# A network's third expert mixture on one Trainium2 core: 16 routed experts run on sorted tiles of rows

### Which function is being tuned?

```python
def _L3_ffn_ref(x, wa, rg, rgb, rw1, rb1, rw2, rb2, sg, sgb, sw1, sb1, sw2, sb2):
    B, S, D, F, E, SH, K = (2, 256, 256, 128, 16, 2, 2)
    def _experts_all(x, g, gb, w1, b1, w2, b2):
        y = jax.nn.gelu(jnp.einsum('bsd,edf->bsef', x, g) + gb, approximate=False)
        y = y * (jnp.einsum('bsd,edf->bsef', x, w1) + b1)
        return jnp.einsum('bsef,efd->bsed', y, w2) + b2
    aff = jax.nn.sigmoid(jnp.einsum('bsd,de->bse', x, wa))
    topk_p, topk_i = jax.lax.top_k(aff, K)
    topk_p = topk_p / jnp.sum(topk_p, axis=-1, keepdims=True)
    combine = jnp.sum(jax.nn.one_hot(topk_i, E, dtype=x.dtype) * topk_p[..., None], axis=2)
    routed = jnp.einsum('bsed,bse->bsd', _experts_all(x, rg, rgb, rw1, rb1, rw2, rb2), combine)
    shared = jnp.sum(_experts_all(x, sg, sgb, sw1, sb1, sw2, sb2), axis=2)
    return x + shared + routed
...
    x = x + jnp.tanh(g_xattn[3]) * _L3_xattn_ref(_layernorm(x, axis=-1), ...)
    x = x + jnp.tanh(g_ffn[3]) * _L3_ffn_ref(_layernorm(x, axis=-1), ...)
```

### What does the change do?

The dense mixture keeps only the two shared experts (4 items). For the routed ones a running count of the choices, made with matmuls of ones and of a triangle (`ranks`), gives each token's place in a list that is sorted by expert and in which each expert begins at a new tile of 128 rows (`places`). GpSimd scatters the normed rows to `rows_in` in memory with 16 indirect DMAs of 128 rows of 1 KB, which was filled with zeros during the attention. 31 tiles then run one after another: the weights of the tile's expert (read from the list by a register) and its rows are loaded, the rows are turned, gate, up, GELU, product and second product follow in plain fp32 without a split, and the result goes to `rows_out`. GpSimd gathers each token's two rows with 16 indirect DMAs, VectorE adds them with their weights, and only then both halves of the output are stored. The weights, biases included, are now one array. The part of the norm that falls to tokens 512 to 767 is turned within the attention's last steps.

```diff
-L3F = Ffn("l3f", 3, 18, 128, 1, ACT.Gelu, True, (8, 32, 32))
+L3F = Ffn("l3f", 3, 2, 128, 1, ACT.Gelu, True, (8, 32, 32))
...
+ROUTED, CHOICES = 16, 2
+TILES = (NTOK * CHOICES + ROUTED * (P - 1)) // P
+TILE_RING = 7
...
@@ SyncE
+            def routed_tiles():
+                def weights(j):
+                    if j >= TILE_RING:
+                        sp.wait_ge(fs["l3f"]["y_ready"], YR + j - TILE_RING + 1)
+                    e = sp.value_load(tile_e[0:1, j:j + 1], min_val=0, max_val=ROUTED - 1)
+                    sp.dma_start(tile_w[j % TILE_RING][:, :], T["l3f_w"][bass.ds(e, 1)].rearrange("e p n -> p (e n)"))\
+                        .then_inc(tile_loaded(j)[0], 16)
+                def rows(j):
+                    sp.dma_start(tile_x[j % TILE_RING][:, :], rows_in[j * P:(j + 1) * P, :])\
+                        .then_inc(tile_loaded(j)[0], 16)
+                sp.wait_ge(place_ready, 2)
+                for j in range(TILE_RING):
+                    weights(j)
+                sp.wait_ge(placed, 16 * CHOICES * NT)
+                for j in range(TILE_RING):
+                    rows(j)
+                for j in range(TILE_RING, TILES):
+                    weights(j)
+                    rows(j)
...
+                if b == 2 * B - 2:
+                    sp.wait_ge(const_ready, 8)
+                    sp.dma_start(rows_in.rearrange("(j p) d -> p j d", p=P),
+                                 zero_rows[:, :].unsqueeze(1).to_broadcast([P, TILES, D])).then_inc(zeroed, 16)
...
@@ GpSimd
+            pool.wait_ge(place_ready, 1)
+            pool.wait_ge(zeroed, 16)
+            for t in range(NT):
+                for k in range(CHOICES):
+                    pool.indirect_dma_start(rows_in[:, :], bass.IndirectOffsetOnAxis(ap=place[:, k, t:t + 1], axis=0),
+                                            h_near[:, t, :], None).then_inc(placed, 16)
+            for j in range(TILES - 4, TILES):
+                pool.wait_ge(*tile_stored(j))
+            for t in range(NT):
+                for k in range(CHOICES):
+                    pool.indirect_dma_start(got[t * CHOICES + k][:, :], None, rows_out[:, :],
+                                            bass.IndirectOffsetOnAxis(ap=place[:, k, t:t + 1], axis=0))\
+                        .then_inc(got_in[t // 2], 16)
...
@@ TensorE
+            def tile_turn(j):
+                pe.wait_ge(*tile_loaded(j))
+                pe.wait_ge(turned_out, TN + j - 1) if j >= 2 else pe.wait_ge(fs["l3f"]["prod_done"], GU)
+                for kb in range(KB):
+                    mm = pe.transpose(ps[j % 2][:, kb * P:(kb + 1) * P], tile_x[j % TILE_RING][:, kb * P:(kb + 1) * P],
+                                      ident[:, :])
+                mm.then_inc(turned, 1)
+            def tile_gates(j):
+                s = fs["l3f"]
+                pe.wait_ge(turned_out, TN + j + 1)
+                if j >= 2:
+                    pe.wait_ge(s["prod_done"], GU + j - 1)
+                w = tile_w[j % TILE_RING][:, 0:KB * 2 * P].rearrange("p (k g f) -> p k g f", k=KB, g=2)
+                for g in range(2):
+                    for kb in range(KB):
+                        mm = pe.matmul(ps[2 + j % 2][:, g * P:(g + 1) * P], w[:, kb, g, :], tile_feat[j % 2][:, kb, :],
+                                       start=kb == 0, stop=kb == KB - 1)
+                mm.then_inc(s["gu_ready"], 1)
+            def tile_down(j):
+                ...
+                pe.matmul(ps[6 + j % 2][:, 0:D], tile_act[:, j % 3, :], tile_w[j % TILE_RING][:, n13:n13 + D],
+                          start=True, stop=True).then_inc(s["y_ready"], 1)
+            last_down(0)
+            last_down(1)
+            pe.wait_ge(logit_sub, 3)
+            turn_part(NEAR_LN, 3, h_near, quantised, (NEAR_LN - 1) * B + 4, ps[5])
+            near_logits(1, ps[4], wg3, 16)
+            last_gates(2)
+            last_gates(3)
+            ranks()
+            last_down(2)
+            last_down(3)
+            weights_turned()
+            bias_products(0)
+            bias_products(1)
+            tile_turn(0)
+            for j in range(TILES + 2):
+                if j + 1 < TILES:
+                    tile_turn(j + 1)
+                if j < TILES:
+                    tile_gates(j)
+                if j >= 2:
+                    tile_down(j - 2)
...
@@ ScalarE
+            def tile_copy(j):
+                act_e.wait_ge(turned, TN + j + 1)
+                act_e.activation(tile_feat[j % 2][:, :, :].rearrange("p k t -> p (k t)"), ps[j % 2][:, 0:D],
+                                 ACT.Copy).then_inc(turned_out, 1)
+            def tile_gelu(j):
+                ...
+                act_e.activation(tile_gated[:, j % 2, :], ps[2 + j % 2][:, 0:P], ACT.Gelu,
+                                 bias=tile_w[j % TILE_RING][:, b:b + 1]).then_inc(s["gated_ready"], 1)
+            def tile_store(j):
+                act_e.wait_ge(fs["l3f"]["y_added"], YR + j + 1)
+                act_e.dma_start(rows_out[j * P:(j + 1) * P, :], tile_y[j % 4][:, :]).then_inc(tile_stored(j)[0], 16)
+            for j in range(TILES + 4):
+                if j < TILES:
+                    tile_copy(j)
+                if 1 <= j <= TILES:
+                    tile_gelu(j - 1)
+                if j >= 4:
+                    tile_store(j - 4)
...
@@ VectorE
+            last_low(1)
+            near_low(2)
+            last_add(0)
+            last_add(1)
+            near_low(3)
+            near_logits(1, ps[4], 4)
+            residual(2)
+            residual(3)
+            ...
+            near_top2(1, 4)
+            v.sem_inc(masks_ready, 1)
+            near_weights(1)
+            choice_weights()
+            last_prod(2)
+            places()
+            last_low(2)
+            last_prod(3)
+            last_low(3)
+            last_add(2)
+            last_add(3)
+            v.wait_ge(fs["l3f"]["y_added"], YR)
+            bias_add(0)
+            bias_add(1)
+            for j in range(TILES + 2):
+                if j < TILES:
+                    tile_prod(j)
+                if j >= 2:
+                    tile_out(j - 2)
+            for c in range(4):
+                v.wait_ge(got_in[c], 16 * 2 * CHOICES)
+                for k in range(CHOICES):
+                    for t in (2 * c, 2 * c + 1):
+                        ins = v.scalar_tensor_tensor(x_tok[:, t, :], got[t * CHOICES + k][:, :],
+                                                     choice_w[:, k, t:t + 1], x_tok[:, t, :], ALU.mult, ALU.add)
+                    link(ins)
+                v.sem_inc(x_added, 1)
```

More of the change, by code:

```diff
@@ L217, with build @@
              ("q", 1, slice(1024, 2048))]
[L220 removed]
+def build(nc, T, out, we_dram, kv_first, kv_cross, rows_in, rows_out):
     ctx = ExitStack()
@@ L263, in build @@
             wo_raw = sb("wo_raw", [P, HEADS, D], where=a)
+        with ExitStack() as a:
+            n_w = 2 * KB * P + D + 2
+            tile_w = [sb(f"tile_w{i}", [P, n_w], where=a) for i in range(5)]
+            sb("tile_w_hold", [P, 12 * 1024 - 5 * n_w], where=a)
+            tile_w += [sb(f"tile_w{i}", [P, n_w], where=a) for i in range(5, TILE_RING)]
+            zero_rows = sb("zero_rows", [P, D], where=a)
+            tile_no = sb("tile_no", [P, 32], I32, where=a)
+            tile_no_f = sb("tile_no_f", [P, 32], where=a)
+            before = sb("before", [P, P], where=a)
+            all_ones = sb("all_ones", [P, P], where=a)
+            last_w2_lo = [sb(f"last_w2_lo{i}", [P, 1, D], F32R, where=a) for i in range(2)]
         w_high, w_low = ({n: sb(f"w{n}_{part}", shape, F32R) for n, shape in wshapes} for part in ("high", "low"))
@@ L415, in build @@
             near_rec = sb("near_rec", [P, NT], where=a)
+        tile_x = [near(f"tile_x{i}", 48 + i, [P, D]) for i in range(TILE_RING)]
+        tile_feat = [near(f"tile_feat{i}", 55 + i, [P, KB, P]) for i in range(2)]
+        tile_gated = near("tile_gated", 57, [P, 2, P])
+        tile_act = near("tile_act", 58, [P, 3, P])
+        tile_y = [near(f"tile_y{i}", 24 + i, [P, D]) for i in range(4)]
+        got = [near(f"got{i}", 28 + i, [P, D]) for i in range(CHOICES * NT)]
+        tile_owner = near("tile_owner", 66, [P, TILES, ROUTED])
+        with ExitStack() as a:
+            sb("place_hold", [P, 60 * 256], where=a)
+            tiles_of = sb("tiles_of", [P, ROUTED], where=a)
+            sums = [sb(f"sums{i}", [P, 8 + ROUTED], where=a) for i in range(2)]
+            tile_base = sb("tile_base", [P, ROUTED], where=a)
+            slot_of = sb("slot_of", [P, NT, ROUTED], where=a)
+            picked = sb("picked", [P, NT, ROUTED], where=a)
+            place_f = sb("place_f", [P, CHOICES, NT], where=a)
+            place = sb("place", [P, CHOICES, NT], U32, where=a)
+            choice_w = sb("choice_w", [P, CHOICES, NT], where=a)
+            tile_e_f = sb("tile_e_f", [P, TILES], where=a)
+            tile_e = sb("tile_e", [P, TILES], I32, where=a)
```

(99 more changed lines are left out.)

135 lines of the change are left out of this document (85 added, 50 removed).

### What does the profiler show before the change?

The page is one execution under the profiler, slowest core; times in us unless marked ns, Lnnn a source line. Parts: engine busy times, 40 slices in busy tenths (PEclk is TensorE's granted clock), DMA queues, the critical chain, the costliest instruction groups (busy, mean ns, idle before and its releaser), DMA issues.

```text
span 1548.4 us, 23834 instructions
## 1 busy us (share of the span) xinstructions
PE 1410.0 (91%) x7482; PEld 1153.7 (75%) x7482; DVE 1097.5 (71%) x2224; ACT 842.7 (54%) x2048; POOL 703.9 (45%) x695
## 2 busy tenths in 40 slices
PE   6978999987899999868998899999889999899998
PEld 3546888775678778657885678888668888787887
DVE  7786656445877776677457678788887777577776
ACT  6744222224666666632224767767677777655453
POOL 0011555432444343236421456655577667544453
PEclk9997999999999999979999999999999999999999
DMA  6222545542000000011101000001101101112232
GB/s 214 88 82 92 168 155 157 186 121 97 26 21 8 15 1 1 1 48 41 48 27 48 28 1 1 1 28 38 66 28 38 46 29 36 41 39 73 81 106 65
DMA packets 45700, 92.53 MB, mean 60 GB/s; under 512 B 5354, under 2 KB 16636, under 8 KB 44572
## 3 DMA queue, kind: packets, MB, share of 16 engines
q1 hardware_dynamic: 45595, 91.25, 18.2%
HBM read 77.47 MB, written 13.76 MB: 59 GB/s over the span
## 4 chain that ended last, share of the span: by engine, by line
PE 61%; DVE 16%; issue 7%; ACT 6%; POOL 4%; DMA 4%; SPq 1%; DVEq 0%; ACTq 0%; POOLq 0%
PE ps L1316 7%; PE ps L1289 7%; PE ps L1267 6%; PE ps L1188 6%; PE ps L1334 6%; PE ps L1397 5%; PE ps L1132 5%; PE ps L1299 4%; PE ps L994 3%; PE ps L1416 3%; PE ps L1278 3%; DMA w<-in_l1f_w 3%; PE ps L1202 2%; PE ps L1148 2%; POOL urs L784 2%
## 5 line engine op out<-in xcount | busy, mean ns | idle before, releaser
L791 POOL TENSOR_TENSOR probs<-probs,prec 128x512 f32<-128x512 f32 x192 | 201.9, 1052 | 326.6 <-DVE prec L2625 326.4
L1835 ACT ACTIVATE probs<-ps,nmax 128x256 f32<-128x256 f32 x384 | 178.7, 471 | 216.9 <-DVE nmax L2618 216.5
L1289 PE MATMUL ps<-k_feat,q_feat 128*128 128x256 f32 x768 | 198.2, 381 | 1.9 <-ACT q_feat L1826 1.9
L1316 PE MATMUL ps<-probs_t,v_tok 128*128 128x256 f32 x768 | 199.0, 382 | 0.0
L784 POOL TENSOR_TENSOR urs<-uve,neg_half 128x4 f32<-128x4 f32 x136 | 136.9, 1007 | 54.9 <-DVE uve L2594 44.3
L2618 DVE TENSOR_REDUCE nmax<-ps 128x2 f32<-128x512 f32 x192 | 131.5, 685 | 32.3 <-PE ps L1289 29.5
L1289 PEld LDWEIGHTS ps<-k_feat,q_feat 128*128 128x128 f32 x768 | 137.1, 191 | 16.1 <-issue 2.7
L1299 PEld LDWEIGHTS ps<-ident,probs 128*128 128x128 f32 x768 | 92.8, 141 | 69.8 <-issue 38.7
L1299 PE MATMUL ps<-ident,probs 128*128 128x128 f32 x768 | 116.4, 274 | 25.6 <-ACT probs_t L1844 24.9
L1316 PEld LDWEIGHTS ps<-probs_t,v_tok 128*128 128x128 f32 x768 | 131.7, 192 | 10.2 <-issue 0.2
L1844 ACT ACTIVATE probs_t<-ps 128x512 f32<-128x512 f32 x192 | 115.2, 600 | 3.0 <-PE ps L1299 3.0
(11 more groups left out here) (332 smaller groups left out, 4081.2 us busy)
## 6 DMA issues: line engine op xcount, KB each, us to landing
last_w<-in_l3f_w SPq DMA_DIRECT2D x36, 256.0 KB, 2.7
w<-in_l1f_w SPq DMA_DIRECT2D x24, 256.0 KB, 6.2
spread_w<-we_dram SPq DMA_DIRECT2D x16, 384.0 KB, 3.8
kv_cross<-kv_out SPq DMA_DIRECT2D x20, 256.0 KB, 2.0
last_w<-in_l3f_w SPq DMA_DIRECT2D x36, 128.0 KB, 2.0
kv_first<-kv_out SPq DMA_DIRECT2D x16, 256.0 KB, 2.0
spread_w<-we_dram SPq DMA_DIRECT2D x16, 256.0 KB, 3.9
w<-in_l2f_w SPq DMA_DIRECT2D x8, 512.0 KB, 3.5
```

The source lines that it names most:

```text
L791: pool.tensor_tensor(p3, p3, spread(prec[g % 3][:, :], [P, TB, S]), ALU.mult)\
L1289: mm = pe.matmul(ps[g % 2][:, j * S:(j + 1) * S], q_feat[:, h, j * P:(j + 1) * P], k_feat[:, kv, :], start=True, stop=True)
L1316: mm = pe.matmul(ps[6][:, 0:S], v_tok[:, tb, kv * P:(kv + 1) * P], probs_t[g % 2][:, tb, :], start=tb == 0, stop=tb == TB - 1)
L1835: ins = act_e.activation(probs[g % 4][:, j, :], ps[g % 2][:, j * S:(j + 1) * S], ACT.Exp, bias=nmax[g % 3][:, j:j + 1], accum_out=psums[g ...
```

### How fast was the old version?

| | us |
|---|---|
| time of 3 runs, median (lowest to highest) | 1553.89 (1549.84 to 1555.58) |
| the profiled execution | 1550.81 |
| its span in the profile | 1548.4 |
| TensorE busy | 1410.0 (91%) |
| VectorE busy | 1097.5 (71%) |
| ScalarE busy | 842.7 (54%) |
| GpSimd busy | 703.9 (45%) |

### What did the forecast say?

TensorE was taken to set the kernel's end. After the attention, 24, 21, 4, 65 and 30 us made 144 us against 166, 22 us less; the zero fill may return a few. Forecast 1535 us, range 1503 to 1576.

### Faster or slower?

Faster: a run takes 1.6% less time than it did.

The changed kernel takes 1526.54 us (median of 4 runs, 1525.63 to 1529.26) against 1552.22 us of the kernel before in the same comparison (4 runs, 1549.84 to 1555.58). The ratio is 0.9836, with a 95% interval of 0.9811 to 0.9861: 25.7 us less, within 21.6 and 29.3.

What follows compares the result with a forecast made beforehand.

Steps and rivals of the forecast that it cites:

- The dense items, 32 of 4.2 us: Dense mixture: one expert on half the tokens costs TensorE 4.2 us; 32 of 36 such items go.
- Norm, router, ranks and row numbers: After the attention: small VectorE steps, residuals and a table load put the row numbers about 24 us after it.
- the prediction's mark: End of the attention, set at about 1382 us; from there to the span's end, 1548.4, is 166 us.
- Sixteen scatters and the first tile, 25 us: Before the tiles: GpSimd issues 16 scatters at 1.3 us, 21 us, plus 4 us for landing and first rows.
- the four terms behind the attention: Row numbers, scatters with first rows, 31 tiles, and store to output: together 144 us against 166.
- the sum: The added-up chain after the attention: 144 us against 166, which is 22 us less.
- Thirty-one tiles of 2.1 us, 65 us: Tile loop: TensorE about 1.3 us, ScalarE 1.0 or more, register read and two issues; 2.1 us a tile, 65 us.
- Store, gathers, additions, output, 30 us: After the tiles: last store, sixteen gathers, additions and output, 2 + 21 + 2 + 5, or 30 us.
- The zero fill: Filling the zero rows, 4 MB ahead of key loads in one queue, may return a few us.
- The other side: Indirect transfers cost GpSimd 2.2 us, not 1.3: 32 add 29 us, about 1562 us; chance of slower 0.26.

### Why was the prediction right, and which of its terms were not?

The prediction was 1535 us, faster, in a range of 1503 to 1576 us; measured were 1526.5 us, 25.7 us less than before where 19 were forecast.

**The main cause.** Two large terms nearly cancel: the arithmetic that the change takes away, and the moving of rows and weights that it puts in its place. With the routed experts left out altogether the kernel took 1415.57 us (one run). Computed densely, 16 experts on all 1024 tokens, they cost 138 us on top of that, and sorted into 31 tiles 111 us; in the traces, from the attention's last addition to the end, the two were 132 and 108 us, since the whole times hold the small gain ahead of the mixture and the spread between runs too. The difference is the gain. TensorE would need only 48 to 55 us of the 111 (31 tiles of 1.55 us, or 1.76 us where it has to wait for a tile): the sorted form is a chain of transfers, so TensorE's work in this part fell by more than half and the time by a fifth.

**The dense items, 32 of 4.2 us.** Right. An item took 2.75 us of first products and, in turn, 1.44 and 1.59 us of second products, 4.26 us on average. That is 136 us for 32 items, against the 132 to 138 us just named.

**Norm, router, ranks and row numbers: 24 us behind an end of the attention at 1382 us.** Too high by 5 us in this trace, and by 2 to 3 in four other kernels, whose clock fell earlier (below). In the kernel before, the attention's last addition into the residual stream had started 4.9 us ahead of that mark, at 1377.1 us, and the norm followed it at once. In the changed kernel the first scatter was issued 23.9 us after the same addition, which is 19.0 us by the prediction's mark.

**Sixteen scatters and the first tile, 25 us.** Too low: 30.6. An indirect transfer of 128 rows took GpSimd 0.96 us and 0.30 us to the next, close to the 1.3 that I had taken; but there were two pauses, 4.87 us after the 7th and 2.03 after the 14th. They go with `dynamic_dma_scratch_size`: with 512 instead of 1024 GpSimd paused after every third scatter and in the gathers too, and the kernel took 1539.75 us (one run). What it waits for in a pause is not shown. Of the 4.87 us, 2.8 come from the loads beside the scatters: with the seven loads of weights moved behind the scatters the pause was 2.04 us; the kernel's time stayed (1526.75 us), as the loop then had seven more weights to load. This term's error and the one before it have opposite signs and the same size, which is luck: by the prediction's mark the four terms behind the attention came to 142.4 us where the sum had 144.

**Thirty-one tiles of 2.1 us, 65 us.** The size was right (62.6 us, 2.0 us each; 64.0 and 64.6 us in two other kernels with the same loop), but not what it was made of. I had put it together from 1.3 us of TensorE, 1.0 of ScalarE and SyncE's register read and two issues, and had named the bytes without a price. TensorE took 1.55 us at least and ScalarE 0.75; the bytes were 0.66 MB a tile, not 0.59, since an expert's weights have 770 columns. The DMA engines set the pace: they were busy for 98% of the time from 1446 to 1485 us at 333 GB/s. With 128 of the 770 weight columns loaded per tile the loop fell to 54.7 us and the kernel to 1517.16 us (ratio 0.9752, 0.9700 to 0.9804, beside 0.9836 of the change). With half of the gate and up products left out the kernel took 1527.51 us, no less. The next limits are SyncE's queue, 1.57 us a tile, and TensorE.

**Store, gathers, additions, output, 30 us.** Right: 30.2 us. Sixteen gathers took 20.2 us without a pause. The median from issue to landing was 2.4 us for the scatters and 2.7 for the gathers.

**The zero fill might return a few us.** It did not. From the attention's first addition into the residual stream to its last load of values but one it was 317.3 us with the 4 MB fill and 317.4 us in the kernel without the routed experts and the fill. (The kernel before had 315.7 us there; what the other 1.6 us are was not tried.)

**What the sum did not hold.** From that load to the attention's last addition it took 92.8 us before and 87.8 to 88.0 us in every kernel after. The loads of the shared experts' weights stand in another order in SyncE's queue, so that a small load that ScalarE waits for no longer stands behind a larger one that waits for GpSimd; this is read from the trace and was not isolated. Giving back what the attention no longer did, a second loading and splitting of both experts' first weights, in the new order of loads, left the distance at 88.0 us. The turning of a part of the norm, which also moved into the attention, was not tried alone.

**Where the 25.7 us lie.** The spans of the two traces differ by 20.9 us. The mixture gained 24.0 us and the attention 5.0 less 1.6, together 27.4, but the changed kernel's trace had come to the attention's first addition 6.5 us later than the one before (975.1 against 968.6 us). That delay is no part of the change: kernels with the same program up to there reached it between 963.6 and 975.1 us. The stretch behind the attention varies too. In the kernel with this second preparation given back, whose program is the same there, it was 152.5 us and not 147.3. So the single terms above are good to a few us, and the 1 to 3 us by which some of them were met are partly chance.

**Clock.** The sum had no term for it. TensorE's granted clock was 0.50 from 1418.5 to 1430 us, where it was busy for 3.0 of 11.5 us, and the first two tiles' eight passes took 1.93 us (clock 0.50) and 1.35 us (0.69) where later ones took 0.89 (1.00); nothing is lost behind them, since the loop waits for bytes. The clock also decides how soon the scatters begin. In the changed kernel it fell only after the router's 16 matmuls, which took 1.96 us at 1.00, and the first scatter came 23.9 us after the attention's last addition. In four of the five other kernels with tiles it had fallen to 0.50 before them; they took 3.6 us, and the scatter came after 26.5 to 26.6 us.

**The other side.** The prediction's way to a slower kernel was an indirect transfer of 2.2 us instead of 1.3 on GpSimd, 29 us more for 32 of them. Pauses included, a scatter came to 1.70 us (27.2 / 16) and a gather to 1.26. With half of `dynamic_dma_scratch_size` they were 2.04 and 1.79, and 13 of the 25.7 us were gone (one run); this was the sensitive term. (29 us on top of the forecast of 1535 would be 1564 us, where the prediction wrote about 1562.)

### What carries over to other kernels?

When a dense computation is made sparse, price the sorted form as a chain: what each indirect transfer costs its engine, how many of them follow each other before the engine pauses (seven scatters here, three with half of `dynamic_dma_scratch_size`), what a tile brings in bytes against what it computes, and the start and the end, beside which no tile runs (30.6 and 30.2 us here). A tile of 128 rows that reloads its expert's weights was bound by bytes here and not by matmuls (0.66 MB in 1.95 us against 1.55 us of TensorE), so the next step is fewer bytes a tile, not fewer passes. It is worth about 8 of the loop's 62.6 us, until TensorE and the queue that issues the loads set the pace. Where loads share a queue, look for a load that waits for a late split and stands ahead of a small one that is wanted at once; here the queue stood for 17 us and it may have cost 5 us, which was not isolated. And where a stage is priced from a trace, count the stage before and its replacement from the same event.

### What did the runs show of the hardware that was not expected?

- GpSimd issued an indirect transfer of 128 rows every 1.26 us, scatter or gather (0.96 us and 0.30 us to the next). With `dynamic_dma_scratch_size` 1024 it paused after the 7th and the 14th of 16 scatters, for 2.03 to 5.32 us in the five kernels with tiles that have this size, with 512 after every 3rd, for 1.98 to 4.43 us. The gathers paused only with 512, after the 3rd and then after every 4th, for 2.34 to 2.64 us; why they pause less than the scatters is open.
- With half of the gate and up products TensorE was busy for 26.8 of the 39 us from 1446 to 1485 us and its granted clock was 0.82; with all of them it was busy for 33.3 us at 1.00. The loop did not become faster: 65.0 us against 62.6.
- The same program, in the same place, met the fall of TensorE's clock to 0.50 at different times: before the router's 16 matmuls in four kernels (3.6 us for them), after them in two (1.96 us at 1.00).
